# The shared expert of a token-choice layer, by quarters of its inner layer over four tiles of tokens

### Which function is being tuned?

```python
x = x + 0.5 * expert_choice(layernorm(x))     # stage 0
x = x + attention(layernorm(x))               # stage 1
x = x + 0.5 * expert_choice(layernorm(x))     # stage 2
x = x + 0.5 * token_choice(layernorm(x))      # stage 3
x = x + relative_attention(layernorm(x))      # stage 4
x = x + 0.5 * token_choice(layernorm(x))      # stage 5

def token_choice(h):                          # 2048 tokens of 128, 8 experts of 512, two per token
    top_v, top_i = top_k(softmax(h @ gate_W.T), 2)
    routed = sum over the two chosen e of  top_v * ((silu(h @ w1_e) * (h @ w3_e)) @ w2_e)
    shared = ((silu(h @ w1_s) * (h @ w3_s)) @ w2_s) / 8       # 128 -> 512 -> 128, for every token
    return 0.5 * shared + 0.5 * routed
```

### What does the change do?

A shared unit is now a quarter of the inner layer (128 of 512) for a group of four tiles. The weights are the stationary operand and the group's 512 columns of tokens move, so that the hidden layer comes out with its inner dimension on the partitions. The transposes and the copy of shared units go. The second layer adds up over four units in one bank, and VectorE adds four tiles to `x` in one instruction at the end of a run of units. Identity products are added in several places, in the token-choice stages and in the stages before them.

```diff
@@ Front.group_logits, Front.tensor
-                self.net.fill(self.net.bank[4], 0 if self.early else 1)
+                self.net.fill(self.net.bank[4], 0 if self.early else 2)
...
-                self.net.fill(self.net.bank[4], (17, 5, 2, 1)[g])
+                self.net.fill(self.net.bank[4], (20, 8, 6, 4)[g])
@@ ExpertChoice.router_logits
         for t in range(HALF):
+            if h and t == HALF // 2:
+                net.fill(self.bank_of(h), 8, slice(P, 2 * P))
@@ TokenChoice.__init__
+        self.last_of_run = [kind == "routed" or i + 1 == n or m % FT == FT - 1 or self.units[i + 1][0] == "routed"
+                            for i, (kind, m) in enumerate(self.units)]
...
+    def outs_before(self, i):
+
+        return sum(self.last_of_run[:i])
@@ TokenChoice.vector, gated
-            dve.wait_ge(self.turned.sem, self.turned.at(0, max(i - 1, 0)))
+            if i >= 2:
+                kind, n = self.units[i - 2]
+                if kind == "shared":
+                    dve.wait_ge(self.down.sem, self.down.at(0, i - 1))
+                else:
+                    dve.wait_ge(self.turned.sem, self.turned.at(0, n + 1))
@@ TokenChoice.vector, out
-            y = net.bank[5 + i % 2][:, 0:D]
+            if not self.last_of_run[i]:
+                return
+            bank = net.bank[5 + self.outs_before(i) % 2]
+            y = bank[:, 0:D]
             dve.wait_ge(self.down.sem, self.down.at(0, i + 1))
             if kind == "shared":
-                v.scalar_tensor_tensor(net.x[:, n, :], y, SHARED, net.x[:, n, :], ALU.mult,
+                at = net.x[:, n // FT * GROUP:(n // FT + 1) * GROUP, :]
+                v.scalar_tensor_tensor(at, bank.rearrange("p (t d) -> p t d", t=GROUP), SHARED, at, ALU.mult,
                                        ALU.add).then_inc(self.out.sem, 1)
@@ TokenChoice.tensor, up
             if kind == "shared":
-                pe.wait_ge(*self.front.lower_ready(n // GROUP))
-                high, low = (part[:, n * P:(n + 1) * P] for part in (net.xnT_upper, net.xnT_lower))
+                pe.wait_ge(*self.front.lower_ready(n // FT))
+                group, f = slice(n // FT * GROUP * P, (n // FT + 1) * GROUP * P), slice(n % FT * P, (n % FT + 1) * P)
+                high, low = net.xnT_upper[:, group], net.xnT_lower[:, group]
...
-                mm(bank, high, upper, start=True, stop=False)
-                mm(bank, high, lower, start=False, stop=False)
-                mm(bank, low, upper, start=False, stop=True).then_inc(self.up.sem, 1)
+                if kind == "shared":
+                    mm(bank, upper[:, f], high, start=True, stop=False)
+                    mm(bank, upper[:, f], low, start=False, stop=False)
+                    mm(bank, lower[:, f], high, start=False, stop=True).then_inc(self.up.sem, 1)
+                else:
...
@@ TokenChoice.tensor, turn_hidden
-            pe.wait_ge(self.hidT.sem, self.hidT.at(0, i))
-            if self.front.early and i == 1:
-                net.fill(net.bank[4], 12)
+            kind, n = self.units[i]
+            if kind == "shared":
+                return
+            pe.wait_ge(self.hidT.sem, self.hidT.at(0, n))
@@ TokenChoice.tensor, down
+            if kind == "shared":
+                pe.wait_ge(self.gated.sem, self.gated.at(0, i + 1))
+                begins = i == 0 or self.last_of_run[i - 1]
+                for q in range(GROUP):
+                    ins = mm(bank[:, q * D:(q + 1) * D], net.hidden[:, i % 2, q * P:(q + 1) * P],
+                             self.w2[:, E, n % FT, :], start=(begins and q == 0),
+                             stop=(self.last_of_run[i] and q == GROUP - 1), skip_group_check=True)
+                ins.then_inc(self.down.sem, 1)
+                return
@@ TokenChoice.tensor, the loop over units
             if self.front.early and i == 0:
+                net.fill(net.bank[6], 13)
                 self.front.turn(pe, T // GROUP - 1)
             if self.front.early and i == 1:
                 self.front.group_logits(pe, T // GROUP - 1)
+                net.fill(net.bank[4], 12)
...
             r = i - 4 - self.late
+            if r == 0:
+                net.fill(net.bank[4], 6)
@@ Attention.tensor, first
-            net.fill(spare, 42 if self.rel else 2)
+            net.fill(spare, 52 if self.rel else 2)
...
-                net.fill(spare, (0, 5, 1, 9, 4, 4)[a] if self.rel else (0, 0, 0, 5)[a])
+                net.fill(spare, (0, 9, 7, 9, 4, 4)[a] if self.rel else (0, 0, 0, 5)[a])
@@ Attention.tensor, step
+            if started and not self.rel:
+                net.fill(net.bank[7], 8)
             if self.follow and n == B - 1:
+                net.fill(net.bank[0], 8)
                 self.follow.turn_probabilities(pe, 0)
...
                 values(n, b, i)
+                if self.follow and n == B - 1:
+                    pe.wait_ge(self.follow.router_steps.sem, self.follow.router_steps.at(0, 6))
+                    net.fill(net.bank[4], 1)
```

More of the change, by code:

```diff
@@ L1047, in __init__ @@
         self.result_rows = net.nc.dram_tensor(f"{name}_results", (T * P * TOP, D), FP32).ap()
+        assert T // GROUP * FT == T
         lead = [("shared", t) for t in range(lead_units)]
@@ L1051, in __init__ @@
         self.first_block = lead_units
+        self.last_of_run = [kind == "routed" or i + 1 == n or m % FT == FT - 1 or self.units[i + 1][0] == "routed"
+                            for i, (kind, m) in enumerate(self.units)]
+        outs = sum(self.last_of_run)
         self.router_steps = Tally(net, "tokens_router_steps", 43, 1)
@@ L1062, in __init__ @@
         self.gated = Tally(net, "tokens_gated", n, 1)
-        self.turned = Tally(net, "tokens_turned", n, 1)
-        self.hidT = Tally(net, "tokens_hidden_T", n, 1)
+        self.turned = Tally(net, "tokens_turned", BLOCKS, 1)
+        self.hidT = Tally(net, "tokens_hidden_T", BLOCKS, 1)
         self.down = Tally(net, "tokens_down", n, 1)
-        self.out = Tally(net, "tokens_out", n, 1)
+        self.out = Tally(net, "tokens_out", outs, 1)
         self.rowsT = Tally(net, "tokens_rows_T", BLOCKS, 1)
@@ L1307, in gpsimd @@
             slot = b % SLOTS
-            pool.wait_ge(self.out.sem, self.out.at(0, self.first_block + b + 1))
+            pool.wait_ge(self.out.sem, self.out.at(0, self.outs_before(self.first_block + b + 1)))
             target = bass.IndirectOffsetOnAxis(ap=net.target[:, b:b + 1], axis=0)
@@ L1332, in hidden_T @@
         def hidden_T(i):
-            act.wait_ge(self.turned.sem, self.turned.at(0, i + 1))
-            act.wait_ge(self.down.sem, self.down.at(0, max(i - 1, 0)))
-            nc.scalar.copy(net.hiddenT[:, i % 2, :, :].rearrange("p f k -> p (f k)"), net.bank[4]
+            kind, n = self.units[i]
+            if kind == "shared":
+                return
+            act.wait_ge(self.turned.sem, self.turned.at(0, n + 1))
+            if n >= 2:
+                act.wait_ge(self.down.sem, self.down.at(0, i - 1))
+            nc.scalar.copy(net.hiddenT[:, n % 2, :, :].rearrange("p f k -> p (f k)"), net.bank[4]
                            ).then_inc(self.hidT.sem, 1)
@@ L1406, in up @@
                 upper, lower = halves(w, i)
-                mm(bank, high, upper, start=True, stop=False)
-                mm(bank, high, lower, start=False, stop=False)
-                mm(bank, low, upper, start=False, stop=True).then_inc(self.up.sem, 1)
+                if kind == "shared":
[3 more added lines that the diff above has]
+                else:
+                    mm(bank, high, upper, start=True, stop=False)
+                    mm(bank, high, lower, start=False, stop=False)
+                    mm(bank, low, upper, start=False, stop=True).then_inc(self.up.sem, 1)
         def read_expert(b):
@@ L1439, in down @@
             kind, n = self.units[i]
-            pe.wait_ge(self.hidT.sem, self.hidT.at(0, i + 1))
-            pe.wait_ge(self.out.sem, self.out.at(0, max(i - 1, 0)))
-            for f in range(FT):
[L1443 to L1448, removed]
+            result = self.outs_before(i)
+            bank = net.bank[5 + result % 2]
+            pe.wait_ge(self.out.sem, self.out.at(0, max(result - 1, 0)))
+            if kind == "shared":
+                pe.wait_ge(self.gated.sem, self.gated.at(0, i + 1))
[5 more added lines that the diff above has]
+                ins.then_inc(self.down.sem, 1)
+                return
+            pe.wait_ge(self.hidT.sem, self.hidT.at(0, n + 1))
+            w2 = self.w2[:, :, :, :].rearrange("p e f d -> p (e f d)")
+            for f in range(FT):
+                ins = mm(bank[:, 0:D], net.hiddenT[:, n % 2, f, :], w2[:, bass.ds(expert[i] + f * D, D)],
+                         start=(f == 0), stop=(f == FT - 1))
             ins.then_inc(self.down.sem, 1)
```

### What does the profiler show before the change?

The page is one execution under the profiler, slowest core; times in us unless marked ns, Lnnn a source line. Parts: engine busy times, 40 slices in busy tenths (PEclk is TensorE's granted clock), DMA queues, the critical chain, the costliest instruction groups (busy, mean ns, idle before and its releaser), DMA issues.

```text
span 989.1 us, 21373 instructions
## 1 busy us (share of the span) xinstructions
PE 895.9 (91%) x7775; PEld 697.4 (71%) x7775; DVE 627.5 (63%) x1852; ACT 428.2 (43%) x839; POOL 308.3 (31%) x391
## 2 busy tenths in 40 slices
PE   6899998988889999899999988888888989999996
PEld 3678865666668788688888844555555568888885
DVE  6677756777666777864444466788887378544444
ACT  1332325777433246424545412454444433454552
POOL 5582001014044257017665301000000010566731
PEclk9999999999799999999999999899999979999998
DMA  7900000000000000001111020000000010111204
GB/s 237 288 12 1 1 1 1 2 2 2 1 2 1 2 22 13 12 7 49 45 44 36 16 85 1 1 1 2 1 2 1 1 43 1 36 44 45 48 24 128
DMA packets 27731, 31.23 MB, mean 32 GB/s; under 512 B 5999, under 2 KB 20214, under 8 KB 27632
## 3 DMA queue, kind: packets, MB, share of 16 engines
q1 hardware_dynamic: 22640, 20.55, 6.8%
q0 software_dynamic: 4992, 9.32, 3.6%
HBM read 22.51 MB, written 8.26 MB: 31 GB/s over the span
## 4 chain that ended last, share of the span: by engine, by line
PE 66%; DVE 22%; ACT 5%; issue 3%; POOL 1%; DMA 1%; DVEq 0%; SPq 0%; POOLq 0%; ACTq 0%
PE bank L1447 9%; DVE score_max L1687 7%; PE banks0to L1407 5%; PE banks0to L844 5%; PE banks0to L1408 5%; PE banks0to L1409 5%; PE banks0to L1984 5%; PE bank L1433 4%; PE banks0to L852 4%; PE bank L863 3%; PE banks0to L1978 3%; PE bank L2073 2%; PE bank L119 2%; PE bank L1997 2%; DVE expert_sum L579 2%
## 5 line engine op out<-in xcount | busy, mean ns | idle before, releaser
L1115 DVE TENSOR_TENSOR hidden<-silu_gate,banks0to 128x512 f32<-128x512 f32 x110 | 75.5, 687 | 142.5 <-PE banks0to L1409 141.0
L1687 DVE TENSOR_REDUCE score_max<-banks0to 128x8 f32<-128x1024 f32 x80 | 98.0, 1225 | 51.1 <-PE banks0to L1984 48.3
L1904 ACT ACTIVATE normed_T<-banks0to 128x1024 f32<-128x1024 f32 x80 | 82.0, 1025 | 92.3 <-PE banks0to L1984 91.5
L1336 ACT COPY hidden<-bank 128x512 f32<-128x512 f32 x110 | 64.6, 587 | 130.7 <-PE bank L1433 130.7
L1447 PE MATMUL bank<-l_w,hidden 128*128 (+1 forms) x880 | 116.6, 275 | 2.7 <-ACT hidden L1336 2.7
L1447 PEld LDWEIGHTS bank<-l_w,hidden 128*128 128x128 f32 x880 | 108.6, 191 | 13.0 <-ACT hidden L1336 3.7
L1298 POOL DMA_INDIRECT stacks_and_choice<-l_ffn_normed,v_tokens x78 | 75.8, 972 | 108.1 <-DVE v_tokens L1285 84.1
L1310 POOL DMA_INDIRECT l_ffn_results<-normed_T,v_tokens x78 | 78.4, 1006 | 73.7 <-DVE normed_T L1136 42.7
L204 POOL TENSOR_TENSOR ln_rstd<-ln_var_eps,minus_half 128x4 f32<-128x4 f32 x24 | 25.5, 1062 | 226.7 <-DVE ln_var_eps L197 226.7
L579 DVE SCALAR_TENSOR_TENSOR expert_sum<-bank,gate,expert_sum 128x128 f32<-128x128 f32 x224 | 63.0, 344 | 46.7 <-PE bank L863 45.0
L1330 ACT ACTIVATE silu_gate<-banks0to 128x512 f32<-128x512 f32 x110 | 65.9, 599 | 37.5 <-PE banks0to L1409 35.5
(11 more groups left out here) (291 smaller groups left out, 1894.5 us busy)
## 6 DMA issues: line engine op xcount, KB each, us to landing
l_w<-in_L_ffn_w_e SPq DMA_DIRECT2D x2, 2048.0 KB, 13.4
stacks_and_choice<-l_ffn_results SPq DMA_DIRECT2D x8, 512.0 KB, 6.0
l_w<-in_L_ffn_w SPq DMA_DIRECT2D x1, 2048.0 KB, 10.8
l_ffn_normed<-stacks_and_choice SPq DMA_DIRECT2D x7, 256.0 KB, 2.3
stacks_and_choice<-l_ffn_normed,v_tokens POOLq DMA_INDIRECT x78, 2.6
l_ffn_results<-normed_T,v_tokens POOLq DMA_INDIRECT x78, 2.3
x_tokens<-in_L_attn_x SPq DMA_DIRECT2D x4, 256.0 KB, 3.8
out_x<-x_tokens SPq DMA_DIRECT2D x4, 256.0 KB, 2.3
```

The source lines that it names most:

```text
L1687: v.reduce_max(out, net.scores[:, 0].rearrange("p r (c k) -> p r c k", c=CH), AX.X).then_inc(self.amax.sem, 1)
L1904: nc.scalar.activation(net.pT[:, i % 2, :, :], net.scores[:, self.key_slot(n, i)], ACT.Exp).then_inc(self.exps.sem, 1)
```

### How long did it take before?

| | before |
|---|---|
| median of 3 runs | 989.64 us (989.5 to 994.19) |
| the profiled execution's own time | 990.98 us, span 989.1 us |
| TensorE matmul busy | 895.9 us, 91% |
| VectorE busy | 627.5 us, 63% |
| ScalarE busy | 428.2 us, 43% |
| chain that ended last | PE 66%, VectorE 22%, ScalarE 5% |
| transposes of the hidden layer (line 1433) | 440 products, 66.2 us busy |
| copies of them (line 1336) | 110, 64.6 us busy |
| identity products (line 119) | 250, 65.6 us busy |
| mean granted clock of TensorE | 0.969 |

### What was expected?

TensorE was taken to bound both token-choice stages after routing arithmetic, VectorE before the rounds; savings of 0.8 + 3.6 + 1.2 + 2.5 + 1.5 = 9.6 us gave 980.0 us, range 974 to 987.

### Did it help?

The kernel needs nearly the same time, 0.46% less.

Over 20 runs each, the changed kernel took 985.85 us (980.94 to 992.71) and the kernel before 991.94 us (987.8 to 998.85); the ratio is 0.9954, with a 95% interval of 0.9932 to 0.9975. So it is faster by half a per cent: about 4.6 us by the ratio (2.5 to 6.7; the two medians stand 6.1 us apart), where 9.6 us was forecast. The time itself lies in the range that was given; the gain is a little under half of the forecast.

The account below looks back on a forecast made before the run.

Parts of the forecast that it names:

- shorter work: Both token-choice stages: 0.8 us before the rounds, 3.6 us after them, 1.2 us at the second stage's end.
- 4.0 us from the clock: Stretches at 260 to 270 us and 805 to 812 us, idle time before them filled: 2.5 us and 1.5 us saved.
- After the rounds four shared units per stage save 0.45 us each: Token-choice stages after the rounds: dropping four transposes per unit saves 3.6 us, if first gathered rows land in time.
- Nothing in the four rounds that move the choices: In these rounds VectorE's loop is as long as TensorE's, so no gain is expected.
- 0.8 us before the rounds: VectorE in charge there saves three small additions in four, about 0.4 us a stage, 0.8 us in all.
- 1.2 us at the end: Second token-choice stage: VectorE's final additions wait for the last shared unit; 1.2 us saved until the results' arrival takes over.
- The way to slower: About 80 identity products ahead of needed TensorE work, half finding no wait, clock still falling: near 995 us; slower 0.05.

### Why the prediction got the direction and missed the size

The main cause of the outcome: the 4.6 us come from the added identity products, which hold up TensorE's clock. With 78 of these 90 products alone in the old kernel it took 986.57 us, ratio 0.9953 (0.9928 to 0.9979), and the median granted clock rose from 0.972 to 0.983; the whole change has 0.9954. The new shared units bring nothing on top, because a new wait eats what they save: TensorE stands idle 6.8 us for the lower half of the first gathered rows, and with VectorE's order mended in three steps a stage, nothing else, the kernel took 982.27 us, ratio 0.9915. Of the 9.6 us forecast, 5.6 us were to come from shorter work and 4.0 us from the clock. By a straight-line fit of time against granted clock over 81 runs the kernel lost 3.0 us at an equal clock and gained 6.9 us from it; that split is a reading, as the clock was not set by hand. So the direction is right in part by luck: the clock gave more than was counted, and covered a loss where the larger gain was expected.

Point by point:

- **"After the rounds four shared units per stage save 0.45 us each: 3.6 us, if the first gathered rows land in time."** This step failed. The condition that it named was met: the rows' transposes run without a wait. The stretch from the end of the rounds that sort the choices to the fourth routed block nevertheless got 4.4 us longer, over both stages. The change lets the second layer read the hidden buffer that the transposes had read, so the buffer comes free only when that layer is done, after the next first layer on TensorE. VectorE's product for the next unit waits for that (VectorE idle for 1.71 us in the first case), and behind it in VectorE's order stood the lower half of the gathered rows, which the next first layer needs. The diff and the kernel showed it: the wait on the transposes in `gated` had become one on `down`, and `step` calls `rows_lower` after `gated`. With the order turned round, the stretch was 2.8 us shorter than before instead of 4.4 us longer. The Trainium skill says in "DVE: scalar operands, raw-bit mode, write accounting and state across instructions", section "Flops that outlive an instruction", that VectorE's queue is one in-order queue. The trace agrees: in the first case the lower half started 1.32 us after its inputs were made, behind an instruction that waited.
- **Nothing in the four rounds that move the choices.** It held in stage 5, where VectorE's instructions started 1.1 us earlier than before throughout. In stage 3 the granted clock fell in the first of the rounds of the profiled execution (0.50 from 424 to 426 us, 1.00 before the change), which cost about 1 us. Just ahead, at 420 to 422 us, TensorE was busy for 0.71 of 2 us, before the change for 1.35. Yet in the execution with VectorE's order mended, the same program up to there, the clock stayed at 1.00 in these rounds.
- **0.8 us before the rounds, from three small additions saved in four.** It held: 0.2 us in stage 3 and 0.6 us in stage 5. In stage 3 VectorE's instructions started 0.65 us earlier than before ahead of the three additions saved and 1.25 us earlier behind them, and the addition for the whole group, next in order, took 0.4 us back; in stage 5 they went from 0.5 to 1.1 us earlier. Another 0.4 us came in stage 3 ahead of these additions (from 0.2 to 0.65 us earlier), which the sum did not have.
- **1.2 us at the end, until the results' arrival takes over.** It held: 1.25 us, and then the results' arrival ended the chain.
- **4.0 us from the clock, in two named places.** The mechanism is right, in that the products raise the clock; size and places are off. The place at 805 to 812 us was cleared (0.54 before, now 1.00), and gave 0.9 us (VectorE's instructions started 0.4 us later than before ahead of it, 0.5 us earlier behind it) where 1.5 us was counted. The place at 260 to 270 us (0.50 before) was not cleared in the profiled execution: TensorE was now busy throughout from 255 to 260 us (before for 3.09 of 5 us), but the half clock came 4 us later and the stretch took 0.3 us longer than before. In the execution with the identity products alone, and in that with VectorE's order mended, the same stretch stood at the full clock and was 4.2 us shorter than before the change, where 2.5 us was counted. Up to there the kernel with the mended order is the same program as the changed one, so the products did not settle whether the clock falls at this place. Over all runs the clock gave 6.9 us by the fit (0.0127 more clock, 5.5 us for 0.01). The new products cost 2.1 us of their own at an equal clock, which the sum did not have.
- **The way to slower** (identity products ahead of needed work, no clock gained) did not come about: with them alone the kernel was 4.0 us faster. What would have made the kernel slower was the other part: with the new units and none of the added products it took 998.59 us, 8.0 us more than before. Where shared units meet routed blocks its trace is 4.3 us longer, and a mean clock of 0.962 instead of 0.971 is about 5 us by the fit; the units save a little elsewhere. So the two parts do not add up (4.0 us faster, 8.0 us slower, together 4.6 us faster): what the products are worth depends on how much idle time the units leave, and which of the added groups of products hold the clock was not measured.

Products that nobody reads, added to the old kernel, moved the median granted clock from 0.972 to 0.983; taking them out of the changed kernel moved it from 0.985 to 0.963. The Trainium skill says in "TensorE: Matmul & The Clock Gate", section "Part 1: The HAM clock gate (the "warmup" mystery)", that "the default state is throttled, and activity releases the throttle". The runs here agree in direction.

### What carries over to other kernels?

When an operation that copied a buffer goes, look who reads the buffer now and when: the buffer comes free later, and the writer's new wait delays everything behind it in its engine's order, though none of that needs the buffer. Put what is ready and what another engine waits for ahead of the instruction that waits. And judge a change on a kernel whose clock swings at an equal clock as well as by its median: here one part made the time and another part hid what it cost.

### What did the runs show that was not expected?

One kernel's executions differ by 12 us (980.94 to 992.71), and nearly all of that is TensorE's granted clock: 5.5 us for 0.01 of its mean, with 1.0 us left over. The stretches at half clock do not stay in place: the changed kernel and the one with VectorE's order mended are the same program up to stage 3's first routed blocks, and from 264 to 274 us one execution stood at 0.52, the other at 1.00. What one costs shows where only one of two traces has it. At 764 to 774 us the kernel before stood at 0.66 and the changed one at 1.00, and there the changed kernel gained 2.3 us, of which it lost 1.7 us when its own half clock came ten microseconds later. An estimate: 0.01 of the mean clock is 9.9 us of TensorE's time in 990 us, and the fit makes it 5.5 us, so a little over half of what the clock takes from TensorE reaches the kernel's time. Making TensorE's work less can make the kernel slower: with the quicker units and without the identity products the mean clock fell from 0.971 to 0.962, which by the fit is 5 us. That TensorE's idle time is what lowers it is argued from these runs and not isolated in one place.
